# Operand rows head by head, 32-row selections, 64-row scores and maxima, and a table for TensorE's order of work

### What is the reference?

```python
# cross0: q, k normalised head by head, then
attn = jnp.einsum('bihd,bjhd->bhij', _ln(q) * scale, _ln(k))
p = softmax(jnp.where(padding_mask[:, None, None, :], attn, -inf))
out = jnp.einsum('bhij,bjhd->bihd', p, v) @ Wo.T + bo
# self: x = _ln(src + attention(src)); x = _ln(x + moe(x, 8 experts, width 256, top 2))
# cross1:
logits = jnp.where(mask[:, None, :, :], MASK_FILL, jnp.einsum('bhsd,bhtd->bhst', q, k))
out = jnp.einsum('bhst,bhtd->bhsd', softmax(logits), v) / sqrt(8) @ Wo + bo
# then a second mixture: 8 experts, width 512, gelu, top 1
```

### What does the change do?

The rows of an operand are ordered head by head, by tables and weights that are permuted on the chip (two tables on VectorE, four weight matrices on GpSimd, small columns and biases by matmuls of one or a few columns). A query operand holds a pair of heads and no zero halves. Selections take 32 rows of the parts and two or four of them are issued alternately, on different rows and into different banks. Maxima and scores are matmuls of 64 rows, alternately on the lower and the upper 64, into two banks. The maxima's rows are written by TensorE as a full 128-row block and added to the query operand by VectorE instead of being copied into it by ScalarE. The pieces of the operands are moved nearly all by ScalarE. Value operands have 9 columns instead of 32, and a value step covers all key tiles of a score step. For the masked attention a reduction goes to a float32 column and a copy puts two of them into the table. What TensorE does in which order stands in tables. The diff, cut to its core; of replaced functions only the new text is shown:

```diff
-VW = 32
+VW = DH + 1
...
+        PIECES = (
+            ((0, 0, 0, 4), (0, 1, 0, 5), (1, 0, 0, 6), (1, 1, 0, 7), (0, 0, 1, 4), (0, 1, 1, 5),
+             (0, 2, 0, 6), (0, 3, 0, 7), (0, 2, 1, 4), (0, 3, 1, 5), (1, 2, 0, 6), (1, 3, 0, 7)),
+            ((0, 0, 0, 4), (0, 1, 0, 5), (1, 0, 0, 6), (1, 1, 0, 7), (0, 2, 0, 4), (0, 3, 0, 5),
+             (1, 2, 0, 6), (1, 3, 0, 7)),
+            ((1, 0, 0, 4), (1, 1, 0, 5), (1, 2, 0, 6), (1, 3, 0, 7)),
+        )
+        ACT_MOVES = ((1, 2, 3, 4, 5, 7, 6, 9, 8, 11, 10),
+                     (0, 1, 3, 4, 6, 5, 7),
+                     (0, 2, 1, 3))
+        DVE_MOVES = ((0,),
+                     (2,),
+                     ())
...
+        TURNS_MADE = ((7, 8, 9, 10, 12, 13, 15, 16, 18, 19, 21, 22, 23, 23, 24, 24),
+                      (4, 7, 8, 8),
+                      (4, 5, 7, 9, 11, 12, 12, 12))
...
+        VALUES_MADE = ((0, 0, 0, 0, 1, 1, 2, 2, 3, 3, 4, 4, 5, 5, 6, 8),
+                       (0, 1, 2, 4),
+                       (0, 0, 0, 2, 3, 4, 5, 8))
...
+        def turns(i):
+            a, order, count = A[i], [], A[i].groups * UNITS
+            for g in range(count):
+                order += [("max", g, b) for b in range(a.maxima)]
+                late = ROWS_LATE[i]
+                if g and late and g - 1 >= ROWS_AT_ONCE[i]:
+                    order.insert(len(order) - a.maxima + late, ("rows", g - 1, 0))
+                if g < ROWS_AT_ONCE[i] or g == count - 1 or not late:
+                    order.append(("rows", g, 0))
+            return order
+        TURNS = [turns(i) for i in range(3)]
...
+        def score_place(s):
+            return (4, 5, 7)[s % 3]
+        TOKENS_EARLY, WARM_VALUES = 2, 1
+        VALUE_BANK = (6, 6, 6, 3)
+        TOKEN_BANK = (0, 1, 2, 6)
...
+            def weights_by_head(n):
+                G.tensor_copy(weights_first[n][:].rearrange("p (h d) -> p h d", d=DH), by_head(pack[n])).then_inc(weights_ready, 1)
...
+            def pieces(i, first, end):
+                for n in ACT_MOVES[i][first:end]:
+                    kq = PIECES[i][n][0]
+                    act.wait_ge(A[i].select_ps, n + 1)
+                    S.activation(piece_operand(i, n), piece_bank(i, n), ACT.Identity, bias=special[kq][:]).then_inc(A[i].act_op, 1)
...
+            def maxima(i, n, g, b):
+                a = A[i]
+                at = n % 2 * 2
+                dve.wait_ge(a.max_ps, g * a.maxima + b + 1)
                 if a.mask == "full":
+                    for j in range(2):
+                        V.tensor_tensor_reduce(out=junk[:, at + j, :], in0=PS[:, at + j, :], in1=mask_qk[:], scale=1.0, scalar=LOWEST,
+                                               op0=ALU.add, op1=ALU.max,
+                                               accum_out=mcol[:, g * a.maxima + b, j:j + 1]).then_inc(a.max_cell, 1)
+                    dve.wait_ge(a.max_cell, 2 * (g * a.maxima + b + 1))
+                    V.tensor_copy(mst[:, g, b, ROW_MAX:P:HALF], mcol[:, g * a.maxima + b, :]).then_inc(a.turn_done, 1)
+                elif a.keys == BANK:
+                    V.tensor_reduce(mst[:, g, b, ROW_MAX:P:HALF], PS[:, at:at + 2, :], AX.X, ALU.max).then_inc(a.turn_done, 1)
                 else:
+                    V.tensor_reduce(mst[:, g, 0:2, ROW_MAX:P:HALF].rearrange("p a j -> p j a"),
+                                    PS[:, at:at + 2, :].rearrange("p j (a k) -> p j a k", k=a.keys),
+                                    AX.X, ALU.max).then_inc(a.turn_done, 1)
+            def max_rows(i, n, g):
+                a = A[i]
+                dve.wait_ge(a.row_ps, g + 1)
+                q = Qop[i][:, g * a.pairs:(g + 1) * a.pairs, :].rearrange("p a (t j w) -> p j (a t) w", j=2, w=HALF)
+                at = n % 2 * 2
+                rows = PS[:, at:at + 2, 0:a.pairs * a.nq // 2].rearrange("p j (c w) -> p j c w", w=HALF)
+                V.tensor_tensor(q, rows, q, ALU.add).then_inc(a.turn_done, 1)
...
+            dve.wait_ge(loaded["fold"], 16)
+            V.tensor_copy(cmat_first[:].rearrange("p (h d) -> p h d", d=DH), by_head(cmat)).then_inc(orders_ready, 1)
+            V.tensor_copy(heads_first[:].rearrange("p (h d) -> p h d", d=DH), by_head(ident)).then_inc(orders_ready, 1)
...
+            def small_columns():
+                mm(PS[:, 3, 0:H + 4], heads_first[:], packs["first"][:, 0:H + 4], start=True, stop=True).then_inc(small_ps, 1)
+            def bias_column(names):
+                for n in names:
+                    at = 32 + BIASES_OF.index(n)
+                    last = mm(PS[:, 3, at:at + 1], heads_first[:], pack[n], start=True, stop=True)
+                last.then_inc(biases_ps, 1)
...
+            def build(i, first, end):
+                a = A[i]
+                for n in range(first, end):
+                    if n == [p[0] for p in PIECES[i]].index(PIECES[i][n][0]):
+                        pe.wait_ge(a.parts_ready[PIECES[i][n][0]], 1)
+                    for before in [m for m in range(first) if PIECES[i][m][3] == PIECES[i][n][3]][-1:]:
+                        piece_left(i, before)
+                kq = PIECES[i][first][0]
+                count = a.per_bank if kq == 0 else HU // 2
+                for c in range(count):
+                    for s in range(PARTS):
+                        for n in range(first, end):
+                            _, u, b, _ = PIECES[i][n]
+                            masked = a.mask == "key" and kq == 0
+                            rows = slice(QUAD * u, QUAD * (u + 1))
+                            pair = u * HU // 2 + c + (0 if kq else b * a.per_bank)
+                            last = mm(piece_bank(i, n)[:, c, :], select[kq][rows, s, pair, :], parts[i][kq][rows, s, :],
+                                      start=s == 0, stop=s == PARTS - 1 and not masked)
+                            if s == PARTS - 1:
+                                if masked:
+                                    last = mm(piece_bank(i, n)[:, c, :], mask_rows[QUAD * u:QUAD * u + 1, :],
+                                              key_rows[QUAD * u:QUAD * u + 1, :], start=False, stop=True)
+                                if c == count - 1:
+                                    last.then_inc(a.select_ps, 1)
...
+            def turn_step(i, n):
+                a = A[i]
+                what, g, b = TURNS[i][n]
+                at = n % 2 * 2
+                if n >= 2:
+                    pe.wait_ge(a.turn_done, n - 1)
                 else:
+                    for j in range(2):
+                        bank_left(i, at + j)
+                    if n == 1:
+                        pe.wait_ge(a.v_ready, a.nk)
+                        pe.wait_ge(biases_ready, 2)
+                if what == "rows":
+                    pe.wait_ge(a.turn_done, max(m for m in range(n) if TURNS[i][m][:2] == ("max", g)) + 1)
+                    for c in range(a.pairs * a.qt):
+                        for j in range(2):
+                            last = mm(PS[:, at + j, c * HALF:(c + 1) * HALF], mst[head_rows(j), g, c, :],
+                                      identb[head_rows(j), head_rows(j)], start=True, stop=True)
+                    last.then_inc(a.row_ps, 1)
+                    return
                 if b == 0:
+                    operands_ready(i, g)
+                for c in range(a.per_bank):
+                    pair, q = divmod(b * a.per_bank + c, a.qt)
+                    pair += g * a.pairs
+                    for j in range(2):
+                        last = mm(PS[:, at + j, c * a.keys:(c + 1) * a.keys], Qop[i][head_rows(j), pair, q * P:(q + 1) * P],
+                                  Kop[i][head_rows(j), pair, :], start=True, stop=True)
                 last.then_inc(a.max_ps, 1)
...
+            def score_step(i, n):
+                a = A[i]
+                g, t = divmod(n, a.steps)
+                pe.wait_ge(a.turn_done, TURNS[i].index(("rows", g, 0)) + 1)
+                banks = [score_place(s) for s in (2 * n, 2 * n + 1)]
+                for s in (2 * n, 2 * n + 1):
+                    if s >= 3:
+                        pe.wait_ge(a.exp_done, s - 2)
+                    else:
+                        bank_left(i, score_place(s))
+                kt = t * a.tiles
                 if a.mask == "full":
+                    for bank in banks:
+                        mm(PS[:, bank, :].rearrange("p (k a q) -> p k a q", k=a.tiles, a=a.pairs), identb[:],
+                           mask_kq[:, kt * P:(kt + a.tiles) * P].rearrange("p (k q) -> p k q", q=P)
+                           .unsqueeze(2).to_broadcast([P, a.tiles, a.pairs, P]), start=True, stop=False, skip_group_check=True)
+                for c in range(a.tiles * a.pairs):
+                    k, p = divmod(c, a.pairs)
+                    pair = g * a.pairs + p
+                    for j in range(2):
+                        last = mm(PS[:, banks[j], c * a.nq:(c + 1) * a.nq], Kop[i][head_rows(j), pair, (kt + k) * P:(kt + k + 1) * P],
```

(158 more changed lines are left out.)

397 lines of the change are left out of this document (123 added, 274 removed).

### What did one profiled run look like?

One profiled execution on the slowest core, in us unless ns is written; L12 is line 12 of the kernel. 1 busy time (PEld: TensorE's weight loads), 2 busy tenths in 40 slices (PEclk: granted clock), 3 DMA queues, 4 the chain that ended last, 5 costly groups with the idle time before them and its releaser, 6 DMA issues.

```text
span 152.3 us, 2981 instructions; the slowest of 8 cores (148.1 to 152.3 us)
## 1 busy us (share of the span) xinstructions
PE 137.8 (90%) x1134; PEld 82.7 (54%) x1134; DVE 79.0 (52%) x216; ACT 86.4 (57%) x202; POOL 44.5 (29%) x69
## 2 busy tenths in 40 slices
PE   7889999999999899789687989987889999899993
PEld 3669344544443344268444459833354554399993
DVE  4302798999974031539761457645968402351121
ACT  4442965596888982035896127202596784069820
POOL 8999959999970000100000010020000000100000
PEclk9999999999999999999999999999999999999988
DMA  5689920000034999840000000000000000000000
GB/s 118 146 205 283 305 76 4 0 4 0 4 103 92 157 283 313 311 161 0 4 0 0 4 0 0 4 0 0 2 0 4 2 0 4 0 0 4 0 0 17
DMA packets 7414, 9.95 MB, mean 65 GB/s; under 512 B 480, under 2 KB 4840, under 8 KB 7400
## 3 DMA queue, kind: packets, MB, share of 16 engines
q1 hardware_dynamic: 7400, 9.76, 23.1%
HBM read 9.30 MB, written 0.46 MB: 64 GB/s over the span
## 4 chain that ended last, share of the span: by engine, by line
PE 49%; issue 24%; DVE 10%; ACT 10%; DMA 3%; POOL 2%; SPq 1%; POOLq 0%; DVEq 0%; ACTq 0%
PE PS L1207 7%; PE PS L1216 7%; PE PS L990 5%; PE PS L1072 5%; ACT prob L514 5%; PE PS L1059 4%; PE PS L1035 4%; DMA pack_keys<-in_keys 3%; PE PS L927 3%; ACT Qop L500 2%; DVE mst L733 2%; PE PS L937 2%; PE PS L942 2%; POOL rs L343 2%; DVE Qop L716 1%
## 5 line engine op out<-in xcount | busy, mean ns | idle before, releaser
L514 ACT ACTIVATE prob<-PS 128x512 f32<-128x512 f32 x56 | 31.6, 597 | 7.2 <-PE PS L1059 6.3
L343 POOL TENSOR_TENSOR rs<-veps,minus_half 128x1 f32<-128x1 f32 (+1 forms) x5 | 2.9, 578 | 85.0 <-DVE veps L642 85.0
L927 PE MATMUL PS<-warm 128*128 128x512 bf16 x91 | 25.1, 400 | 0.9 <-POOL warm L363 0.9
L733 DVE TENSOR_REDUCE mst<-PS 128x2 bf16<-128x1024 f32 (+1 forms) x20 | 23.6, 1219 | 3.1 <-PE PS L1035 3.0
L1059 PE MATMUL PS<-Qop,Kop 128*128 128x128 bf16 (+1 forms) x160 | 20.0, 242 | 1.6 <-ACT prob L514 0.5
L1072 PE MATMUL PS<-prob,Vop 128*32 128x128 f32 (+1 forms) x320 | 20.0, 326 | 1.4 <-ACT osb L520 0.8
L1035 PE MATMUL PS<-Kop,Qop 128*128 128x512 bf16 (+1 forms) x64 | 17.1, 353 | 1.1 <-DVE Qop L716 0.6
L1059 PEld LDWEIGHTS PS<-Qop,Kop 128*128 128x128 bf16 x160 | 11.7, 98 | 11.6 <-ACT prob L514 5.1
L743 DVE RECIPROCAL rden<-PS 128x4 f32<-128x4 f32 (+1 forms) x12 | 2.3, 190 | 22.4 <-PE PS L1083 22.4
L927 PEld LDWEIGHTS PS<-warm 128*128 128x128 bf16 x91 | 9.2, 106 | 8.0 <-issue 2.2
L1216 PE MATMUL PS<-w2s,hid 128*128 128x128 f32 x96 | 13.3, 288 | 0.0
(11 more groups left out here) (175 smaller groups left out, 182.1 us busy)
## 6 DMA issues: line engine op xcount, KB each, us to landing
w1s<-in_w SPq DMA_DIRECT2D x1, 2064.0 KB, 12.2
w2s<-in_w SPq DMA_DIRECT2D x1, 2048.0 KB, 17.5
w1s<-in_w SPq DMA_DIRECT2D x1, 1032.0 KB, 10.0
w2s<-in_w SPq DMA_DIRECT2D x1, 1024.0 KB, 13.0
pack_middle_rows<-in_middle_rows SPq DMA_DIRECT2D x1, 520.0 KB, 9.2
pack_middle<-in_middle SPq DMA_DIRECT2D x1, 449.5 KB, 7.8
kept_k<-kparts SPq DMA_DIRECT2D x1, 384.0 KB, 3.4
Kop<-kept_k SPq DMA_DIRECT2D x2, 192.0 KB
```

What stands on the lines that cost most here:

```text
L514: S.activation(prob[:, u % 2, s * BANK:(s + 1) * BANK], PS[:, score_bank_of(a, u, s), :], ACT.Exp, scale=a.exp_scale).then_inc(a.exp_done, 1)
L733: V.tensor_reduce(mst[:, u, per * b:per * (b + 1)], PS[:, at:at + a.max_width, :].rearrange("p b (h k) -> p (b h) k", k=a.keys), AX.X, ALU ...
L927: mm(PS[:, bank, :], repeated(P), repeated(BANK), start=True, stop=True)
```

### What were the times without the change?

| what | value |
|---|---|
| median time, 3 runs | 154.08 us (154.01 to 154.12) |
| profiled execution's own time | 154.09 us |
| its span, slowest core | 152.3 us (cores 148.1 to 152.3) |
| busy: PE, DVE, ACT, POOL | 137.8, 79.0, 86.4, 44.5 us |
| parts of the first attention's operands ready; its first maximum starts | 20.00; 23.66 us |
| stretch 18.9 to 32.2 us (first attention up to its first exponential): PE, DVE, ACT busy | 13.22, 12.28, 8.40 us |
| stretch 32.2 to 57.3 us (its exponentials): PE, DVE, ACT busy | 23.73, 14.87, 21.43 us |
| stretch 67.7 to 83.8 us (self-attention): PE, DVE, ACT busy | 13.13, 9.87, 11.10 us |
| stretch 104.7 to 127.5 us (second cross-attention): PE, DVE, ACT busy | 21.23, 13.63, 15.71 us |
| granted TensorE clock of the core, as a share of full speed | 1.00 up to 140 us, 0.89 after |

### What was predicted before the run?

TensorE's program order and the chain maximum, row, score, exponential were taken to set the pace. Terms -5.5 + 0.5 - 3.5 - 0.5 + 0.5 = -8.5 us gave 145.6; 0.7 taken back for waits made 146.3 us, between 143.3 and 150.5.

### Faster or slower?

New time over old: 1.0174, so slower.

The changed kernel takes 156.94 us (median of 4 runs, 156.07 to 158.05), beside 154.05 us for the kernel before on the same chip: a ratio of 1.0174, with a 95% interval of 1.0132 to 1.0217. It is slower by 1.7%. The forecast was 146.3 us. The profiled execution took 156.68 us; its span is 154.9 us. Some executions of every kernel here are several per cent longer, with the cores of one die at a lower clock: the ratios leave them out, the medians and ranges count them all.

A forecast was written before the change was run, and what follows sets the result against it.

The forecast's parts named there:

- The opening: Before the first attention: first reduction near 22.1 us instead of 23.66; reordered tables, small columns and bias columns lose 0.5 us.
- First attention: First attention stage: paired 64-row scores and maxima overlap, last exponential near 51.5 us instead of 57.28, 5.5 us saved.
- Self-attention: Self-attention stage: one operand piece on VectorE instead of six, last exponential near 79.3 us against 82.88, 3.5 us saved.
- 0.5 us given back in the first attention's tail: End of the first attention: the last value step takes two key tiles instead of one, about 0.5 us lost.
- Second cross-attention: Third attention stage: VectorE's masked maxima and row additions take some 17 us, 106.2 to 123.4, against 123.48; 0.5 us saved.
- The rival: Attention stages: lighter TensorE work is granted the lower clock, doubling matmul times, about 157 us; 0.05 for slower overall.

### Why was the prediction wrong?

The prediction expected 146.3 us, faster by 8; the kernel took 156.94 us beside 154.05, slower by 2.9. The main cause is one collision: GpSimd's addition to the whole key operand of the second cross-attention (128x4096, 10.6 us) moved from 27.2 us to 18.5 us on the slowest cores, because the zero fills ahead of it were taken out, and while it ran VectorE's casts and subtractions from SBUF to SBUF were held. A cast of 128x256 took 10.6 us instead of 0.3, and TensorE waited 10.4 us for the query parts. With the addition made to wait until the query parts were done, by one added line, the changed kernel took 146.76 us. That this lies 0.5 us from the forecast is partly chance: in the median core the last exponential came 10.1 us earlier than in the kernel before, where the forecast had 7.8 for the whole, and a wider spread between the cores took the difference back.

Step by step:

- **The opening, where it failed.** The step was "the parts are ready at 20.0 us and the first reduction can start near 22.1", with 0.5 us counted as lost to the reordered tables. Over the eight cores the median of that start moved from 22.75 to 32.73 us, 10 us later where the step, with its 0.5 us, made it 1 us earlier. These 11 us are as much as the distance between forecast and result (10.6 us). With the addition made to wait it was 21.62 us, with the tables and small columns still in, so the step's own estimate was sound for the work that it looked at. It looked at VectorE's and TensorE's new work and never at GpSimd's queue, from which the change removed about 8 us of fills ahead of an instruction of 10.6 us. The time of that instruction was in the profile before.
- **First attention.** Forecast: from first reduction to last exponential 29.4 us instead of 33.6. Measured: 30.6 us in the changed kernel, with the clock at 1.2 GHz up to 51 of the 64 us on the slowest core, and 27.5 us (median) with the addition made to wait. So the rebuilt stage won more than was thought. What the overlapping 64-row matmuls and the row copies moved to VectorE each brought, no run separates.
- **Self-attention.** Forecast: 3.5 us saved at the last exponential, with 0.5 us given back in the first attention's tail. Measured from one attention's last exponential to the next: 25.60 to 23.03 us, 2.6 us saved. The forecast counted no loss by the clock here: on the core of the changed kernel that kept 1.00 from 70 to 90 us the stretch took 22.36 us, 3.2 us saved, and on the slowest, with 0.57 from 80 to 90 us, 23.94 us.
- **Second cross-attention.** Forecast: 0.5 us saved. Measured over the stretch that ends with its last exponential: 45.07 to 42.70 us, 2.4 us saved; the term was too small. What was mis-sized is VectorE's chain of masked reductions, reads, copies and row additions, estimated at some 17 us. It ran from 111.56 to 126.12 us on the slowest core, 14.6 us, where the kernel before needed 16.9 from its first masked reduction to its last row copy.
- **The rival.** The strongest way to a slower kernel was said to be the lower clock, with about 157 us. The number came out, the reason did not. The clock did fall: the cores' means went from 0.98 to 1.00 down to 0.87 to 0.91. But with 38 more warming matmuls, which kept TensorE busy through most of the held time, the kernel still took 155.26 us, and with the held time gone it took 146.76 us although the clock still fell to 0.50 to 0.88 between 30 and 40 us. The held operation costs 8 to 10 us on each core. The lower clock costs up to some 4 us in the first attention (27.2 us on a core with 1.00 and 0.83 from 20 to 40 us, 31.2 us on one with 0.50 and 0.53, both with the addition made to wait) and up to 1.6 us in the self-attention.

Two more runs tell the cause from its neighbours. Cut into eight instructions at the same early place, the addition let the kernel run in 147.89 us: it is the length of one instruction that holds VectorE. And with five useless fills of 1.9 us each put back in front of it, the kernel took 148.4 us: taking such fills out is what exposed the collision.

The page SBUF — State Buffer of the Trainium skill, section "Who interferes with whom", says that a VectorE instruction with two SBUF inputs contends with a GpSimd instruction that reads SBUF, but not with one that only writes it. By the same section a copy or cast in one of VectorE's two-port modes contends with GpSimd, and a reduction, or an operation with at most one SBUF input outside those modes, does not. The traces agree in each of these cases: 9.02 us for a subtraction of two SBUF operands beside the addition and 0.43 beside fills, a cast of 1.84 us beside a fill of 1.80, and three reductions in 3.67 us and an addition with one operand in PSUM in 0.41 us beside the long addition. The section also says that whoever comes first has the shared ports for its whole instruction. For the casts the traces agree, as they ended 0.15 us after the addition's recorded end; the held subtractions ended 1.2 to 1.5 us ahead of it, and there the measurement counts.

What stays open: why the clock falls at 30 to 40 us with the collision gone. No run changed TensorE's own program inside the attention. It is not shown either how much of the spread between cores (136.3 to 145.0 us in the profile with the addition made to wait, 148.1 to 152.3 before) comes from it; the start of the first reduction alone differs there by 5.9 us between cores. The metric is the slowest core, so that run gained 7.6 us over the kernel before where the median of the last exponential came 10.1 us earlier.

### What carries over to other kernels?

When a change takes work out of an engine's queue, follow what comes behind it in that queue and ask what it will now meet. A long GpSimd instruction that reads and writes SBUF belongs where VectorE reads PSUM or reduces; behind one wait it cost nothing that could be seen, and cut into pieces of about 1.5 us some 0.4 us for each VectorE operation beside it. And a small VectorE operation whose duration equals the rest of a GpSimd instruction is held, not slow: compare the two end times.

### What did the runs show of the hardware?

- The kind of operation sets when it is let go. A held cast of the changed kernel ended 0.15 us after the GpSimd addition (29.42 and 29.27 us on core 2), held subtractions of two SBUF operands 1.2 to 1.5 us before its recorded end (28.62 and 29.80 us on core 0, 29.86 and 31.31 on core 1). Core 0 shows both beside one addition, which ended at 29.80 us: the next operation with two SBUF operands ran at its usual 0.48 us, and the cast after it was held again, until 29.95 us (on core 6 it went the same way). GpSimd's spans are rough, so the distances are a reading and no more; the order on core 0 does not depend on them.

```profile
28.54 0.47 DVE L692 SCALAR_TENSOR_TENSOR rest_q<-centred_q,small,qparts 128x256 f32<-128x256 f32 x1
29.05 0.90 DVE L866 CAST qparts<-rest_q 128x256 bf16<-128x256 f32 x1
```

- Matmuls on 64 rows do overlap in pairs. With 1.00 granted, four of 512 columns took 0.61 us in the changed kernel, where two on 128 rows took 0.59 us before:

```profile
111.02 0.61 PE L1051 MATMUL PS<-Kop,Qop 64*128 64x512 bf16 x4 [0.65 <-ACT Qop L525]
...
25.20 0.59 PE L1035 MATMUL PS<-Kop,Qop 128*128 128x512 bf16 x2
```

- The lower clock lasted long beside much recorded work: on the changed kernel's slowest core TensorE was busy for 8.3 of 10 us from 30 to 40 us and for 8.2 from 40 to 50 us, with 0.50 granted in both.
